# A natural chunk's relu ahead of the copy of transposed features on ScalarE, with four feature buffers in place of two

### Which function is being tuned?

```python
def _L1_gnn_ref(nodes, edges, We1, be1, We2, be2, Wn1, bn1, Wn2, bn2, senders, receivers):
    edge_in = jnp.concatenate([edges, nodes[receivers], nodes[senders]], axis=-1)
    h = jax.nn.relu(edge_in @ We1 + be1)
    new_edges = h @ We2 + be2
    agg = jax.ops.segment_sum(new_edges, receivers, num_segments=nodes.shape[0])
    node_in = jnp.concatenate([agg, nodes], axis=-1)
    h2 = jax.nn.relu(node_in @ Wn1 + bn1)
    return h2 @ Wn2 + bn2
```

### What was edited?

The copy of the transposed features had two buffers that took turns by place, so the copy of chunk q waited for the pre-activation of chunk q-2. Now slots chunks and natural chunks have two buffers each, and the copy waits for the pre-activation of chunk q-3 (of q-2 in the last window, which has slots chunks alone). In ACT's order, the relu of the natural chunk q-3 now comes ahead of the copy of chunk q.

```diff
-        fT = [carve(145 + 2 * i, 4 * P) for i in range(2)]
+        fT_slots = [carve(145 + 2 * i, 4 * P) for i in range(2)]
+        fT_nat = [carve(61.5 + 2 * i, TN // 2 * P) for i in range(2)]
...
+        def features_of(j, odd, q):
+
+            kind, c = place(j, q)
+            return fT_slots[(c + odd) % 2] if kind == "slots" else fT_nat[c % 2]
...
-                        last = nc.tensor.matmul(PS[:, to:to + P], fT[i][rows, n * P:(n + 1) * P], wtwo[rows, :],
+                        last = nc.tensor.matmul(PS[:, to:to + P], features_of(j, odd, q)[rows, n * P:(n + 1) * P], wtwo[rows, :],
                                                 start=False, stop=True, skip_group_check=True)
...
                     act.wait_ge(fT_made, count_at(j, q))
-                    if not isinstance(j, int) or j > 0 or q >= 2:
-                        act.wait_ge(pre_made, count_at(j, q) - 2)
-                    nc.scalar.activation(fT[(q + odd) % 2][:, 0:n], PS[:, 2048:2048 + n], ACT.Copy).then_inc(fT_kept, 1)
+                    back = 2 if isinstance(j, int) and j == PAIRS_N else 3
+                    if not isinstance(j, int) or j > 0 or q >= back:
+                        act.wait_ge(pre_made, count_at(j, q) - back)
+                    nc.scalar.activation(features_of(j, odd, q)[:, 0:n], PS[:, 2048:2048 + n], ACT.Copy).then_inc(fT_kept, 1)
...
                     for q in range(NC if isinstance(j, int) and j == PAIRS_N else SEQ):
-                        keep_features(j, odd, q)
                         if q >= 3 or not first:
                             messages(*earlier(j, odd, q, 3), "natural")
+                        keep_features(j, odd, q)
                         if q >= 2 or not first:
                             store_hots(*earlier(j, odd, q, 2))
                             messages(*earlier(j, odd, q, 2), "slots")
```

### What did one profiled run look like?

How to read it: one execution, slowest core, us unless ns; L and a number is a source line. 1 busy time by engine, 2 the same in 40 slices (tenths; PEclk the granted TensorE clock), 3 DMA queues, 4 the chain that set the end, 5 groups by cost and what they waited for, 6 DMA issues and landing times.

```text
span 4696.3 us, 127256 instructions
## 1 busy us (share of the span) xinstructions
PE 3708.0 (79%) x48218; PEld 3256.7 (69%) x48218; DVE 2881.5 (61%) x3816; ACT 1611.5 (34%) x2668; POOL 2499.5 (53%) x2291
## 2 busy tenths in 40 slices
PE   0777699997999996388888888888866777777396
PEld 0656588886999996366666666666646766676396
DVE  6999888885111103377777777777645666666502
ACT  0333399994000002132322232222214444444200
POOL 0288865665655657676666666666402444444200
PEclk9776799998999998699999999999988999999798
DMA  5501288889999994577777777777625767677596
GB/s 170 225 29 29 66 318 319 325 318 287 403 366 417 417 417 158 170 256 248 242 246 242 248 247 236 245 237 243 208 81 175 269 232 255 222 251 240 162 406 253
DMA packets 430076, 1159.85 MB, mean 247 GB/s; under 512 B 111175, under 2 KB 250422, under 8 KB 422712
## 3 DMA queue, kind: packets, MB, share of 16 engines
q1 hardware_dynamic: 331478, 919.45, 55.5%
q0 software_dynamic: 66016, 114.12, 8.4%
q10 hardware_dynamic: 32256, 121.34, 6.5%
HBM read 791.79 MB, written 364.93 MB: 246 GB/s over the span
## 4 chain that ended last, share of the span: by engine, by line
DMA 28%; issue 23%; PE 18%; POOL 13%; DVE 12%; ACT 2%; POOLq 1%; SPq 1%; ACTq 1%; DVEq 0%
DMA feat_slot<-SK,sidx_p 19%; POOL arena L848 7%; POOL feat_slot L924 5%; DVE arena L2422 4%; PE PS L1265 4%; PE PS L1370 4%; DMA arena<-feat_slot 3%; PE PS L1359 3%; PE PS L1364 3%; DMA hots<-arena 2%; DMA sidx_p<-SK 2%; ACT arena L1766 2%; DVE arena L2374 2%; DVE arena L2357 1%; ACTq L1774 1%
## 5 line engine op out<-in xcount | busy, mean ns | idle before, releaser
L924 POOL DMA_INDIRECT feat_slot<-SK,sidx_p x900 | 1100.8, 1223 | 566.7 <-DMA feat_slot<-SK,sidx_p 274.0
L967 POOL DMA_INDIRECT arena<-tab_l_src,SK x864 | 938.7, 1086 | 462.6 <-issue 255.6
L848 POOL TENSOR_TENSOR arena<-arena 128x448 f16<-128x448 f32 x343 | 363.5, 1060 | 668.7 <-ACT arena L1724 668.5
L1265 PE MATMUL PS<-arena 128*128 128x192 bf16 (+1 forms) x7203 | 616.6, 248 | 103.4 <-DVE arena L2176 62.1
L1265 PEld LDWEIGHTS PS<-arena 128*128 128x128 bf16 x7203 | 607.8, 99 | 110.7 <-DVE arena L2176 62.3
L1432 PE MATMUL PS<-arena 128*128 128x128 f16 x4802 | 459.5, 223 | 134.1 <-DVE arena L2357 73.5
L2422 DVE TENSOR_TENSOR arena<-arena 128x896 f32<-128x896 f32 (+1 forms) x319 | 327.9, 1028 | 352.0 <-ACT arena L1766 308.3
L1751 ACT ACTIVATE arena<-PS 128x512 f32<-128x512 f32 (+1 forms) x319 | 175.3, 550 | 1042.4 <-PE PS L1370 1031.2
L1364 PE MATMUL PS<-arena 128*128 (+1 forms) x4178 | 426.2, 225 | 47.5 <-DVE arena L2391 47.5
L1390 PE MATMUL PS<-arena 128*128 128x384 bf16 x2089 | 414.9, 336 | 35.8 <-DVE arena L2429 35.7
L1436 PE MATMUL PS<-arena 128*128 (+1 forms) x4802 | 438.7, 195 | 0.0
(11 more groups left out here) (274 smaller groups left out, 6386.5 us busy)
## 6 DMA issues: line engine op xcount, KB each, us to landing
arena<-slot_rows SPq DMA_DIRECT2D x343, 448.0 KB, 6.1
arena<-cnt_t SPq DMA_DIRECT2D x147, 896.0 KB, 8.3
hots<-arena ACTq DMA_DIRECT2D x175, 672.0 KB
arena<-hots SPq DMA_DIRECT2D x175, 672.0 KB, 4.6
arena<-cnt_t SPq DMA_DIRECT2D x147, 672.0 KB, 9.8
cnt_t<-arena SPq DMA_DIRECT2D x49, 1568.0 KB
cnt_s<-arena SPq DMA_DIRECT2D x49, 1568.0 KB
arena<-cnt_s SPq DMA_DIRECT2D x49, 896.0 KB, 11.8
```

What stands on the lines that cost most here:

```text
L848: pool.tensor_tensor(halves[i][:, n:2 * n], gated[i], halves[i][:, 0:n], ALU.subtract).then_inc(msg_lo, 1)
L924: pool.indirect_dma_start(feat_slot, bass.IndirectOffsetOnAxis(ap=sidx_p[odd][:, n:n + 1].bitcast(u32), axis=0), fwin[h][:, t * D:(t + 1) ...
L967: pool.indirect_dma_start(qgot[n % 3][:, slot_of[t] * P:(slot_of[t] + 1) * P], None, tab_src[4], bass.IndirectOffsetOnAxis(ap=gidx[odd][:, ...
L1265: last = nc.tensor.matmul(PS[:, at:at + w3], ring[u % RING][:, of:of + P], esplit[:, (i * CH + w) * w3:(i * CH + w + 1) * w3], start=u == ...
```

### How fast was the old version?

| | |
|---|---|
| median of three runs | 4708.41 us |
| profiled execution | 4697.9 us |
| its span | 4696.3 us |
| PE, DVE, ACT, POOL busy, of the span | 79%, 61%, 34%, 53% |
| PE, DVE, ACT, POOL busy, 2400 to 2600 us | 171.06, 153.35, 59.10, 134.63 of 200 us |
| granted clock and DMA share there | 0.99, 0.75 |
| L1751, ACT's copy: count, mean, idle before | 319, 550 ns, 1042.4 us, of them 1031.2 for L1370 |
| L1766 as releaser of L2422 (VectorE) | 308.3 us of idle time |

### What was expected?

The prediction took TensorE's work, about 7.4 us of 8.6 per pair of chunks, as the bound in layer 1's edge stage. A gain of 24 x 4.5 x 0.8 = 86 us gave 4,622 us, between 4,570 and 4,688.

### Did it help?

The kernel now needs 3.0% less time.

The kernel after takes 4560.06 us (median of four runs, 4555.5 to 4563.26) against 4704.11 us for the kernel before in the same sitting: a ratio of 0.9698, with a 95% interval of 0.9677 to 0.9719. The profiled spans are 4696.3 and 4558.5 us, 137.8 us apart.

What follows compares the result with a forecast made beforehand.

Steps and rivals of the forecast that it cites:

- the wait that goes: Layer 1's edge stage, steady stretch: VectorE's 1.81 us wait for ACT's relu of the natural chunk, 221.4 us in 1,000, goes.
- what bounds the steady stretch: Layer 1's edge stage: TensorE, busy 171.06 of 200 us, about 7.4 us of 8.6 for a pair of chunks.
- the term that was put at nothing: At the 24 changes of window no gain: transfers are not shortened, a faster pace only makes TensorE wait longer.
- 7.8 us: Steady stretch of layer 1's edge stage: expected time of one slots and one natural chunk together, down from 8.60 us.
- the 0.8 of the sum: Layer 1's edge stage: 0.8 us saved for each pair of chunks that gives the gain, about 4.5 of 6.5.
- The forecast's own sum: Gain over layer 1's edge stage: 24 x 4.5 x 0.8 = 86 us.
- The feared side: Edge stage: gathered rows, transfers and GpSimd's gathers set the pace; time stays near 4,700 us; within 0.5% had chance 0.12.

### Why was the forecast right in kind and short in size?

**The cause of the gain.** ACT copied the transposed features of chunk q ahead of the relu of natural chunk q-3, and the copy waited for TensorE to end a pre-activation (4.94 us a time) because the features had two buffers. The relu's input lay ready for 1.78 us, VectorE waited for the relu (221.4 us in 1,000), and TensorE waited for VectorE's selections (51.9 us in 1,000). After the change the relu starts within 0.03 us of its input, and both waits are gone. The kernel fell from 4704.11 to 4560.06 us. Either part of the change alone takes the relu's wait away: with the new order alone the kernel took 4601.75 us (ratio 0.979), with the four buffers alone 4565.6 us (0.9697), with both 4560.06 us (0.9698). So the cause is that the relu no longer stands behind a copy that waits for TensorE. The order, put on top of the buffers, adds nothing that can be measured. Without them it gets about 101 of 144 us: the copy still waits, the slots relu stands behind it, and TensorE waits longer for features.

**Right: the wait that goes, and what bounds the steady stretch.** The forecast said that the wait of 1.8 us goes and that TensorE's own work bounds what is left, about 7.4 us for two chunks. Both came out: in the steady stretch the chain of the kernel after is TensorE alone, and two chunks take 7.38 us in place of 8.60.

**Wrong: the term that was put at nothing.** The forecast held that at a change of windows the faster pace only makes TensorE wait longer for its features, so it gave about 2 of the 6.5 pairs of chunks in a pair of windows no gain. The runs show the opposite. Across a change (2.5 pairs of chunks) the time fell from 24.54 to 21.48 us, which is half of the 6.06 us saved in a pair of windows, or 73 us of the gain over 24 pairs. TensorE's wait for features fell too, from 2.8 to 1.8 us in a pair of windows. What the forecast had left out is that the relu stood behind the copy there as well, and longest: VectorE waited 7.90 us for it at 2618.76 in the kernel before, behind a TensorE that had itself stood still for 3.26 us. That was the longest of its 98 waits for this relu in 1,000 us.

**Also wrong: 7.8 us where 7.38 was measured.** TensorE's need was read as 7.4 us, and then a margin was put on top for which no row stood. An undisturbed pair of chunks went from 8.60 to 7.38 us and saves 1.22, not 0.8. Yet in the mean the four pairs of chunks inside a pair of windows save 3.0 us together, 0.75 each; the stop at every second change and VectorE's waits for gathered rows fall into them too. So the 0.8 of the sum came near the mean by luck. The forecast's own sum with the measured 7.38 gives 24 x 4.5 x 1.22 = 132 us. That lies near the measured 144 only because it has too much for the pairs inside and too little for the changes.

**The feared side.** The fear was that copy and sum would wait for gathers and transfers instead. It came true in part only: VectorE waits 49.9 us in 1,000 for gathered rows after the change (9.3 before) and 81.1 us for the relu of slots chunks (5.4 before), and TensorE's wait for the slots features is 32.9 us (46.6 before). Neither is the sole limit: with a sixth of the gathers left out the time stayed at 4558.5 us. With seven selection tiles in place of four it fell to 4532.6 us, but 24 us of that lie in the last windows. With both edits it is 4510.24 us and every second pair of windows takes 48.7 us, close to TensorE's own 48.0. The other pairs take 55 to 57 us, for a stop of TensorE of about 5 us where its loop turns, which the forecast did not have.

### What carries over to other kernels?

In an engine that works in program order, look for an instruction that waits long for something late and has short, ready work behind it that others need: the cost is that work's delay (1.8 us a time here), not the wait's own length (4.9 us). More buffers, or a swap of the two, cure it; here the buffers gained more (4565.6 against 4601.75 us). When a wait goes away, the next limit is the fullest engine's work per period, and here it was right as it stood (7.4 us read from the busy share, 7.38 measured) for the undisturbed stretch. And do not put the irregular stretches at nothing without their rows: the delay can be largest there, as it was at the changes of windows (7.90 us).

### What did the runs show of the hardware?

**GpSimd's gathers slow down beside some work of VectorE.** The same 864 gathers have a median of 948 ns before and 1166 ns after (maxima 2829 and 1903). In the mean they went from 1086 to 1167 ns, as their busy time grew from 938.7 to 1007.9 us. In the kernel after, the 69 gathers during which VectorE did nothing took 939 to 995 ns. In these rows VectorE stood still from 2589.56 to 2594.66, waiting for rows:

```profile
2585.37 1.72 POOL L973 DMA_INDIRECT arena<-tab_l_src,SK  x1 [0.30 <-issue]
...
2590.69 0.94 POOL L973 DMA_INDIRECT arena<-tab_l_src,SK  x1 [0.30 <-issue]
```

But a busy VectorE doesn't always lengthen a gather. These are two gathers of the kernel after, each beside one instruction of VectorE:

```profile
2544.49 0.68 DVE L2381 TENSOR_SCALAR arena<-arena,pnum 128x1792 bf16<-128x1792 bf16 x1
2544.69 1.29 POOL L973 DMA_INDIRECT arena<-tab_l_src,SK  x1 [0.30 <-issue]
...
2631.76 1.00 DVE L2436 TENSOR_TENSOR arena<-arena 128x768 f32<-128x768 f32 x1
2631.77 0.94 POOL L973 DMA_INDIRECT arena<-tab_l_src,SK  x1 [0.30 <-DMA arena<-tab_l_src,SK]
```

The second took 0.94 us, though VectorE was busy all along. Of the gathers that met a single line of VectorE, 16 beside L2416 and 29 beside L2429 have a median of 0.94 us, 19 beside a part of L2436 1.23 us, and 34 beside a part of L2381 1.29 us. Whether the instruction or the moment at which it meets the gather decides was not separated.

The Trainium skill's page "SBUF — State Buffer", section "SBUF: two separate sides", says that VectorE and GpSimd share one pair of ports under an exclusive lock, and that GpSimd can't write the descriptors of its transfers while VectorE holds that pair in one of its two-port modes. The trace agrees in so far as gathers take 0.94 us beside an idle VectorE, up to 1.72 us beside a busy one in the rows above, and not beside every instruction. No run here shows the lock itself.

In the kernel after, GpSimd had 795 us of work in 1,000 and 205 us of idle time before gathers, 169.6 of them with no releaser in the trace. A forecast that takes the gathers' time from before is 7% too short in the mean here.

**A stop of TensorE costs more than itself.** After 2.36 us without work the granted clock was 0.50 for 6 us, in which the trace has 36 matmuls of TensorE; the 5.3 us at 1.00 that followed have 71. Estimated from these rows, that is some 3 us on top of the stall. After another stop of the same kind, of 3.56 us, it was 0.50 for 3.4 us (2697.03 to 2700.44).

**The turn of a loop stops TensorE.** At every second change of windows, where TensorE's program goes back to the start of its loop, TensorE stands still with nothing in the trace that it waits for: 2.1 to 4.5 us in the kernel after, and 4.4 to 6.0 us with seven selection tiles and a sixth of the gathers left out. In all 70 such stops of the seven kernels a load of 16 KB of code starts 2.6 to 3.2 us before TensorE goes on. A pair of windows with the stop takes 57.9 us in the kernel after, one without it 49.9. That the load of code is what TensorE waits for was not tried by a run.
